# Four fused graph layers: adjacency quarters transposed earlier in the first layer's feature loop

### Which function is being tuned?

```python
h = jnp.maximum(_layernorm(x), 0.0)
x = x + (A @ (h @ W0 + b0)) / jnp.sum(A, axis=0)[:, None]   # L0, A = (adj != 0)
...
x = x + _L1_gnn_ref(h, adj, L1_gnn_weight)     # (adj+I) scaled by rowsum^-0.5 on both sides
...
x = x + _L2_gnn_ref(h, adj, L2_gnn_weight, L2_gnn_bias)  # attention weighted by adj
...
x = x + _L3_gnn_ref(h, adj)                    # (adj + normalised mask) @ h / degree
```

### Which lines change?

Three things move. The quarters of the first eight tiles are all transposed inside the loop: one every second step in steps 1 to 7, then one in each step from 8 to 35; tile b may be used by TensorE from step 4b + 9 on (before: 18, 23, 27 and 31). VectorE's two column sums of the first group go into steps 24 and 30. On ScalarE the column sums of blocks 8 and up go one into each step from 21 on. In the load order, half 1 goes ahead of x part 2, and x part 3 goes behind halves 2 and 3.

```diff
-        QUARTER_STEPS = (9, 11, 15, 16) + tuple(range(18, STEPS0)) + (STEPS0 - 2, STEPS0 - 1)
-        EARLY_TILES = len(QUARTER_STEPS) // 4
-
-        def quarters_in(s):
-
-            return [n for n, step in enumerate(sorted(QUARTER_STEPS)) if step == s]
-
-        def tile_step(b):
-
-            return sorted(QUARTER_STEPS)[4 * b + 3]
+        def quarters_by(s):
+
+            return s // 2 if s < 8 else s - 4
...
-                    open_b = [b for b in range(GB) if s >= tile_step(b) + 2 and progress[b] < min(NB, s - 4)]
+                    open_b = [b for b in range(GB) if s >= 4 * b + 9 and progress[b] < min(NB, s - 4)]
...
             load_x(sp, 1, (0, 2, 1, 3))
             load_half(sp, 0, (0, 2, 1, 3))
+            load_half(sp, 1, (0, 2, 1, 3))
             load_x(sp, 2, (0, 2, 1, 3))
-            load_half(sp, 1, (0, 2, 1, 3))
-            load_x(sp, 3, (0, 2, 1, 3))
             load_half(sp, 2, (0, 2, 1, 3))
             load_half(sp, 3, (0, 2, 1, 3))
+            load_x(sp, 3, (0, 2, 1, 3))
...
-                for n in quarters_in(s):
+                for n in range(quarters_by(s), quarters_by(s + 1)):
                     transposed(n // 4, n % 4)
...
                 if 3 <= s < NB + 3:
                     low0(s - 3)
-            for k in range(EARLY_TILES, 8):
-                for i in range(4):
-                    transposed(k, i)
-                column_sums(0, k - EARLY_TILES, GW)
+                if s in (24, 30):
+                    column_sums(0, (s - 24) // 6, GW)
...
-            for t in range(4 * DSUMS, NB):
+                if s >= 21:
+                    column_sum(0, 8 + s - 21, GW)
+            for t in range(24, NB):
                 column_sum(0, t, GW)
```

### What did one profiled run look like?

The page is one execution under the profiler, slowest core; times in us unless marked ns, Lnnn a source line. Parts: engine busy times, 40 slices in busy tenths (PEclk is TensorE's granted clock), DMA queues, the critical chain, the costliest instruction groups (busy, mean ns, idle before and its releaser), DMA issues.

```text
span 1324.7 us, 26725 instructions
## 1 busy us (share of the span) xinstructions
PE 1266.0 (96%) x9548; PEld 942.2 (71%) x9548; DVE 1012.3 (76%) x2273; ACT 629.8 (48%) x1480; POOL 365.8 (28%) x422
## 2 busy tenths in 40 slices
PE   6999999989999999989999999999999977899998
PEld 4788888854555555567776777776777655688887
DVE  7969999998355555589888878988889988776542
ACT  6654664546123223266656656656666653211111
POOL 2000000022322322223332323332323223466433
PEclk9999999999999999999999999999999999999999
DMA  9999999930212210224744553544544414250500
GB/s 229 260 292 353 389 372 388 352 132 17 61 51 64 65 56 10 75 92 155 203 146 137 175 176 119 163 127 152 176 137 143 148 60 122 68 150 27 147 25 25
DMA packets 122898, 199.93 MB, mean 151 GB/s; under 512 B 13200, under 2 KB 83856, under 8 KB 122768
## 3 DMA queue, kind: packets, MB, share of 16 engines
q1 hardware_dynamic: 115568, 194.04, 46.5%
q10 hardware_dynamic: 7200, 4.20, 1.1%
HBM read 147.85 MB, written 50.33 MB: 150 GB/s over the span
## 4 chain that ended last, share of the span: by engine, by line
PE 69%; issue 12%; DVE 9%; POOL 5%; ACT 2%; DMA 2%; SPq 2%; ACTq 0%; DVEq 0%; POOLq 0%
PE ps L1823 12%; PE ps L1619 8%; PE ps L1620 8%; PE ps L1732 7%; PE ps L1581 6%; PE ps L1582 6%; PE ps L1717 5%; PE ps L1718 5%; POOL ring L694 3%; PE ps L1784 3%; PE ps L1749 2%; DMA acc<-in_adj 2%; DVE ring L796 2%; DVE ring L1043 1%; SPq L431 1%
## 5 line engine op out<-in xcount | busy, mean ns | idle before, releaser
L694 POOL TENSOR_TENSOR ring<-ring 128x512 f16<-128x512 f32 (+3 forms) x133 | 152.0, 1149 | 326.3 <-ACT ring L1493 326.3
L1581 PE MATMUL ps<-val_hi,ring 128*128 128x257 f16 x1024 | 225.2, 273 | 0.0
L1582 PE MATMUL ps<-val_lo,ring 128*128 128x256 f16 x1024 | 225.2, 273 | 0.0
L1619 PE MATMUL ps<-ring,acc 128*128 128x512 fp8e4 x512 | 195.1, 381 | 5.8 <-DVE acc L934 5.8
L1732 PE MATMUL ps<-hnt 128*128 128x512 f16 (+3 forms) x864 | 196.3, 363 | 1.0 <-DVE ring L1043 1.0
L1620 PE MATMUL ps<-ring,acc 128*128 128x512 fp8e4 x512 | 195.1, 381 | 0.0
L796 DVE STREAM_TRANSPOSE ring<-acc 128x1024 uint8<-128x1024 uint8 x128 | 151.0, 1218 | 26.5 <-DMA acc<-in_adj 26.4
L1717 PE MATMUL ps<-val_hi,ring 128*128 128x257 f16 x490 | 134.7, 275 | 21.1 <-POOL ring L694 12.2
L1372 ACT ACTIVATE hnt<-ring 128x512 bf16<-128x512 uint8 (+1 forms) x192 | 115.1, 600 | 73.0 <-DVE ring L796 73.0
L1717 PE MATMUL ps<-val_hi,hs 128*128 128x257 f16 x534 | 145.8, 273 | 1.2 <-DVE hs L1050 0.6
L1749 PE MATMUL ps<-val_hi,hs 128*128 128x257 f16 x534 | 145.8, 273 | 0.0
(11 more groups left out here) (234 smaller groups left out, 2369.6 us busy)
## 6 DMA issues: line engine op xcount, KB each, us to landing
acc<-in_adj SPq DMA_DIRECT2D x256, 256.0 KB, 8.1
turned_dram<-ring SPq DMA_DIRECT2D x56, 512.0 KB, 2.9
ring<-turned_dram SPq DMA_DIRECT2D x224, 128.0 KB, 2.9
at_dram<-ring SPq DMA_DIRECT2D x32, 512.0 KB, 9.1
ring<-at_dram SPq DMA_DIRECT2D x64, 256.0 KB, 3.9
ring<-at_dram SPq DMA_DIRECT2D x24, 512.0 KB, 3.9
ring<-at_dram SPq DMA_DIRECT2D x9, 1024.0 KB, 9.8
xs<-in_x SPq DMA_DIRECT2D x12, 256.0 KB, 10.3
```

Source lines behind the costliest of these rows:

```text
L694: nc.gpsimd.tensor_tensor(lo2[m % 2][:, k:GW], p2t[m % 2][:, k:GW], hi2[m % 2][:, k:GW], ALU.subtract).then_inc(sem["lo2_done"], 1)
L1581: nc.tensor.matmul(ps[:, k % 8, 0:D + 1], lhs, val_hi0[:, t, 0:D + 1], start=(t == 0), stop=False)
L1582: last = nc.tensor.matmul(ps[:, k % 8, 0:D], lhs, val_lo0[:, t, :], start=False, stop=(t == NB - 1))
L1619: nc.tensor.matmul(ps[:, bank + c, :], g_hi[:, t, c * P:(c + 1) * P], src, start=(t == 0), stop=False)
```

### What were the times without the change?

| | |
|---|---|
| time, median of 3 | 1330.13 us (1326.51 to 1332.88) |
| the profiled execution | 1326.51 us, span 1324.7 us |
| TensorE matmul busy | 1266.0 us (96%) |
| VectorE busy | 1012.3 us (76%) |
| ScalarE busy | 629.8 us (48%) |
| GpSimd busy | 365.8 us (28%) |
| quarter transposes, line 796 | 128 of 1218 ns, 151.0 us busy, 26.5 us idle before them, 26.4 us of it ended by the adjacency loads |
| layer-0 matmuls, lines 1581 and 1582 | 1024 each, 225.2 us busy each (they overlap in the pipeline) |

### What did the forecast say?

In the first layer every limit was taken to lie close to the next, later layers to be TensorE-bound. 11 us lost less 2.5 recovered gave some +8 us: 1338 us, range 1328 to 1346.

### Did it help?

New time over old: 1.0083, so slower.

The changed kernel takes 1340.82 us (median of 19 runs, 1336.94 to 1348.03) where the kernel before, in the same sessions, takes 1328.42 us (19 runs, 1325.57 to 1340.78): 1.0083 times the time, 95% interval 1.0065 to 1.0099, or some 11 us slower. The profiled execution has a span of 1337.7 us against 1324.7 us.

A forecast was written before the change was run, and what follows sets the result against it.

The forecast's parts named there:

- The blocks opened sooner: First layer, up to 60 us: up to some 35 more blocks, 7.6 us, could fall into TensorE's idle time.
- The loads are full: First layer: DMA share 1.03 to 1.06 from 20 us on, so the sixteenth half lands at 92 to 95 us.
- The wait in step 34: Step 34, first layer: low part 31, held behind the sixteenth half, releases TensorE at about 95 us, 11 us later.
- What comes back at the layer's end: First layer's end: TensorE, late itself, finds VectorE less late; 2 to 3 us of 5.8 us idle recovered.
- The later layers: Layers after the first: unchanged and TensorE-bound.

### Why was the prediction right, and where its mechanism was not?

**Direction and size.** Forecast was 1338 us, +8, as 11 us lost in the first layer less 2.5 that come back; measured +11 us (1.0083, interval 1.0065 to 1.0099). In the two profiled executions the terms are 15.8 us lost less 2.3, and 13.0 at the end of the span. The loss was sized too small, and the way to it was another, as below: that the time came out near the forecast is in part luck.

**The main cause.** The feature work, which could run ahead, was put behind quarters of the adjacency matrix whose loads had not landed. The DMA share is 1.03 to 1.08 from 20 to 100 us before and after, and the ninth quarter is transposed at 45.15 us before and at 44.99 us after, but in step 22 then and in step 12 now. VectorE waits 5.25 us in step 1 and 4.56 us in step 12 for loads. TensorE therefore waits 7.42 and 4.96 us for low parts of the features (what VectorE stores of each projected block) and is idle 24.0 us instead of 14.7 before 60 us. With only the last eight quarters and the two column sums put back behind the loop the kernel still took 1339.04 us (1.0073, interval 1.0035 to 1.0112), with 23.0 us idle before 60 us and no idle time from there to the layer's end. So the loss is there without the late part of the change. That run kept the new load order; with the old order put back in the whole change the idle time before 60 us was still 24.15 us, so this idle time comes from the early placement and not from the order. The early placement with nothing else changed was not run.

**The blocks opened sooner.** The prediction said that up to 35 blocks, 7.6 us, could fall into idle time. The first block started 2.3 us sooner and the idle time before 60 us grew by 9.3 us. The tile was opened nine steps earlier, but its quarters were transposed only 3.6 to 6.8 us sooner: when the steps themselves wait for loads, a tile that is opened earlier by step number gains less in time.

**The loads are full.** The DMA share did stay above 1.0 up to 240 us, but that did not pin the time of the late halves: at a share of 1.03 the queues moved 344 GB/s in 80 to 100 us for 286 before. The thirty-first quarter, for which VectorE had waited until 94.99 us before, ran at 92.56 us without a wait, so the sixteenth half had landed at least 2.4 us sooner. The forecast was 92 to 95 us.

**The wait in step 34: the step that failed.** The prediction had TensorE released at about 95 us by the low part of feature block 31, held in step 34 behind the sixteenth half. The low part was indeed done at 94.4 us, but the quarters ahead of it waited for no load, and TensorE was busy without a gap from 80 to 100 us: it was far enough behind to have blocks left. The forecast of 26 us idle came out at 25.0 by another way, which is luck. With only the last quarters moved into the loop, packed into its last six steps, the kernel took 1337.65 us (1.0064, interval 1.0035 to 1.0093) and TensorE was busy 9.82 us of the 20 from 60 to 80. So late quarters can cost as much, but there too the step failed: the low part of block 31 was done at 94.3 us, while TensorE's last wait had ended at 79.35 us, with the low part of block 29. The prediction had TensorE work through its blocks until that one last release; in its program order they stand behind projections, and each projection needs an earlier low part. Either placement costs about the whole, so undoing one alone helps little.

**The early waits: left out.** The prediction looked for waits on loads at the loop's end and not in steps 1 to 12. The Trainium skill ("DMA: Bandwidth & Descriptors", "Rules for kernel authors") advises to issue a load early, compute, and wait on its semaphore late. Here the waits moved early, and the trace agrees: TensorE's idle time before 60 us grew from 14.7 to 24.0 us.

**The clock: left out.** Behind the two long waits the granted clock was 0.50 in 20 to 28 us and 48 to 52 us (1.2 GHz), and TensorE's work for the layer lasted 5.5 us longer. Filling the waits with matmuls whose results are not used kept the clock at 1.00, and the layer ended only 2.0 us sooner (one pair of traces; 1338.62 us, 1.0064, interval 1.0037 to 1.0092). In that trace the load for the ninth quarter also came 2.05 us sooner (42.94 for 44.99 us), so the clock's own share lies between nothing and some 2 us. The rest of the slow work cost nothing; much of it lay ahead of another wait and only shortened it.

**The load order: not priced.** Put back in the changed kernel it gave 1339.92 us (1.0088, interval 1.0065 to 1.0112), so it is not what makes the loss there. Alone in the kernel before the new order gave 1.0034 (1.0001 to 1.0066), with 4.2 us of slower work up to the layer's end, the clock at 0.57 and 0.58 in 28 to 36 us: a small cost of its own that does not add to the larger one.

**What comes back at the layer's end.** The prediction counted 2 to 3 us, because VectorE would be found less late. From the last matmul of the layer (+15.8 us) to the first projection of the next (+13.5 us) 2.3 us did come back, but TensorE's wait for operands hardly fell, from 5.8 to 5.4 us, so the reason given was not the one. What differs is the clock. Windows of TensorE at this place (busy, granted clock, DMA share, GB/s), before and then after:

```profile
288.00:292.00 4.00, 2.39 (x6) 0.72 0.92 323
292.00:296.00 4.00, 3.76 (x15) 0.85 0.44 181
```

```profile
302.00:306.00 4.00, 2.84 (x14) 1.00 0.95 366
306.00:310.00 4.00, 2.08 (x10) 1.00 0.29 118
```

The kernel before ran part of this stretch at a lowered clock and the kernel after did not. That this makes up the 2.3 us is read from the two traces and was not tried.

**The later layers.** Right: of the 13.5 us at the next layer's first projection 13.0 are left at the end of the span.

**Not tried.** Moving ScalarE's column sums into the loop was not run by itself. The first of them stands at 66.6 us in the trace after, and from 60 us to the layer's last matmul TensorE is idle only 1.0 us, so they can have cost it no more than that there.

### What carries over to other kernels?

When one engine runs two streams of work in one program order, put each piece behind what it needs and not behind what it can be paired with: a load-bound stream placed early gives its own waits to the stream that could run ahead. To see whether earlier placement can help at all, compare in time, not in step numbers, when the load-bound item runs before and after (45.15 and 44.99 us for the ninth quarter here). And when two constraints lie within a few microseconds, test each half of a change alone in both directions, since each may cost about the whole (1.0073 and 1.0064 against 1.0083 together). Where the landing of a load moves by 2 us from one trace to the next, as here from 44.99 to 42.94, a gain of 2 us is not yet the edit's.

### What was not expected of the hardware?

After TensorE's waits of 7.42 and 4.96 us the granted clock was 0.50 while the following work ran, and a projection took 2.04 us for 1.03 us; after the waits of up to 1.3 us in the kernel before it stayed at 1.00 up to 60 us. The clock column does not tell all: the first projection of either kernel, behind a first wait of 8.8 and 9.2 us, also took 2.07 and 2.08 us, while the column reads 1.00 there; why is open. And loads that seem saturated were sensitive to the order of use: two parts of x, two megabytes, loaded behind adjacency halves instead of ahead of them made the DMA share fall from 1.04 to 0.92 between 40 and 50 us, and the last quarter came 9.5 us later. Last, a DMA share above 1.0 is not one rate: at 1.03 the queues moved 286 GB/s in the kernel before and 344 in the kernel after, both in 80 to 100 us.
